# Rest keys and key mask as 32x32 products, and the last expert's outputs chunk by chunk

**Profiler page.** One profiled execution on the slowest core, in us unless ns is written; L12 is line 12 of the kernel. 1 busy time (PEld: TensorE's weight loads), 2 busy tenths in 40 slices (PEclk: granted clock), 3 DMA queues, 4 the chain that ended last, 5 costly groups with the idle time before them and its releaser, 6 DMA issues.

```text
span 509.1 us, 10566 instructions
## 1 busy us (share of the span) xinstructions
PE 466.2 (92%) x3770; PEld 262.9 (52%) x3770; DVE 350.2 (69%) x1117; ACT 284.7 (56%) x500; POOL 109.2 (21%) x147
## 2 busy tenths in 40 slices
PE   5999989999998999899999999999769889898995
PEld 2324433432445343254436884358748438795775
DVE  6989688699588889859786335176874226544786
ACT  2376437727825754753775456736344675448672
POOL 5710300040310030082002300360042240005210
PEclk9999999999999999999998998999869999899999
DMA  6693100000100000002000104010020410011000
GB/s 199 165 313 107 39 0 3 0 22 2 38 1 1 1 23 0 2 32 88 1 2 16 48 24 115 0 43 1 22 64 24 123 54 7 18 44 48 12 22 23
DMA packets 31978, 22.19 MB, mean 44 GB/s; under 512 B 5672, under 2 KB 28472, under 8 KB 31928
## 3 DMA queue, kind: packets, MB, share of 16 engines
q1 hardware_dynamic: 29528, 17.90, 12.1%
q0 software_dynamic: 1536, 3.15, 2.1%
q10 hardware_dynamic: 864, 0.47, 0.3%
HBM read 13.98 MB, written 7.54 MB: 42 GB/s over the span
## 4 chain that ended last, share of the span: by engine, by line
PE 59%; DVE 24%; ACT 12%; issue 3%; POOL 1%; DMA 1%; ACTq 0%; DVEq 0%; POOLq 0%
PE ps L1974 8%; DVE q_feat L1591 8%; PE ps L2035 5%; PE ps L2043 4%; ACT probs L956 4%; PE ps L2021 3%; PE ps L2018 3%; PE ps L1808 3%; PE ps L2074 2%; PE ps L1961 2%; PE ps L1962 2%; PE ps L2057 2%; PE ps L1964 2%; ACT L902 2%; PE ps L1963 2%
## 5 line engine op out<-in xcount | busy, mean ns | idle before, releaser
L1591 DVE TENSOR_REDUCE q_feat<-ps 128x6 f16<-128x924 f32 (+1 forms) x96 | 93.6, 1015 | 41.0 <-PE ps L2074 30.2
L956 ACT ACTIVATE probs<-ps 128x1024 f32<-128x1024 f32 x80 | 80.0, 1029 | 22.5 <-PE ps L2021 11.9
L1808 PE MATMUL ps<-ones,ident 128*128 128x512 f16 x171 | 48.7, 397 | 6.0 <-DVE minus_round L1187 4.7
L1974 PE MATMUL ps<-ew,hidden 128*128 x360 | 53.3, 296 | 0.0
L1974 PEld LDWEIGHTS ps<-ew,hidden 128*128 128x128 f32 x360 | 46.8, 204 | 1.9 <-issue 1.0
L1961 PE MATMUL ps<-tile_hot,eb_rows 128*128 128x128 f16 x180 | 40.8, 227 | 3.5 <-ACT slot_t L871 3.3
L871 ACT ACTIVATE slot_t<-ps 128x256 f16<-128x256 f16 x45 | 17.2, 383 | 43.1 <-PE ps L1948 43.1
L1962 PE MATMUL ps<-slot_t,ew_hi 128*128 128x128 f16 x180 | 41.0, 228 | 0.1
L722 POOL DMA_INDIRECT y_back<-slots_out,places x24 | 25.4, 1058 | 72.5 <-DMA slots_out<-hidden 66.0
L1964 PE MATMUL ps<-slot_t,ew_lo 128*128 128x128 f16 x180 | 40.8, 227 | 0.0
L1963 PE MATMUL ps<-slot_t,ew_hi 128*128 128x128 f16 x180 | 40.8, 227 | 0.0
(11 more groups left out here) (334 smaller groups left out, 1014.0 us busy)
## 6 DMA issues: line engine op xcount, KB each, us to landing
slot_rows<-slots_in SPq DMA_DIRECT2D x9, 256.0 KB, 3.4
slots_out<-hidden SPq DMA_DIRECT2D x9, 256.0 KB, 2.3
hidden<-moe_w_dram SPq DMA_DIRECT2D x1, 2048.0 KB, 10.5
slots_in<-slot_rows SPq DMA_DIRECT2D x2, 960.0 KB, 7.0
out_dram<-y_sum SPq DMA_DIRECT2D x4, 256.0 KB, 2.5
x_in<-x_dram SPq DMA_DIRECT2D x3, 256.0 KB, 2.9
slot_rows<-slots_in SPq DMA_DIRECT2D x3, 192.0 KB, 3.9
slots_out<-hidden SPq DMA_DIRECT2D x3, 192.0 KB, 2.1
```

Source lines behind the costliest of these rows:

```text
L956: nc.scalar.activation(probs[:, slot:slot + 2, :], bank(2 * (k % 2), 2).rearrange("p (c t) -> p c t", c=2), ACT.Exp).then_inc(exped[l].sem, 1)
L1591: nc.vector.tensor_reduce(shift[:, :, h0:h0 + n], scores.rearrange("p s (h k) -> p s h k", k=KEYS), AX_X, ALU.max, negate=True).then_inc(m ...
L1808: nc.tensor.matmul(bank(i), ident16[:], ones16[:].unsqueeze(1).broadcast_to([P, TILES, P]), start=True, stop=True)
L1974: mm = nc.tensor.matmul(slot_out_bank(m, k)[:, at:at + D], slot_hidden[:, k % 2, c], ew2_flat[:, c * D:][:, bass.ds(first_of[m, k], D)], s ...
```

**Old kernel.**

| what | value |
|---|---|
| time, median of 3 runs | 513.39 us (512.42 to 514.13) |
| the profiled execution's own time | 510.84 us |
| its span in the profile | 509.1 us |
| granted TensorE clock, mean | 0.976 of full speed |
| busy: PE, DVE, ACT, POOL | 92%, 69%, 56%, 21% |
| chain that ended last: PE, DVE, ACT | 59%, 24%, 12% |

**Computes.**

```
x = x + attention0(layernorm(x), ctx, ctx, mask)       # 16 heads of 8, 154 context keys, masked keys get -10000
x = x + bit_ffn(layernorm(x))                          # quantised linear, depthwise convolution, silu, linear
x = x + attention1(layernorm(x), ctx, ctx)             # as attention0 with projections Wq, Wk, Wv, Wo, no mask
x = x + experts(layernorm(x))                          # 8 experts of 128 -> 512 -> 128, the two nearest weighted

scores = einsum('bhqd,bhkd->bhqk', q, k) / sqrt(8)     # attention
out    = einsum('bhqk,bhkd->bhqd', softmax(scores), v)
```

**Patch.** The rest keys' scores are made by sixteen products of 32x32 where four products of 128x128 (with zeros off the diagonal blocks) stood. Within a group the head of number `j` keeps strip `j` of the partitions if the group is even and gets strip `j ^ 2` if it is odd, so that the eight products of two groups use eight different blocks of the array. Their values follow in the same way: one call handles two groups with eight 32x32 blocks, where each group had four products of 128 rows and 32 columns. The mask of a pair is added by eight 32x32 products where two of 128x128 stood; for the second bank they read a copy of the mask with exchanged partition halves, made by two DMA transfers for each sequence. ScalarE copies the rest keys in one instruction where it took four. The last expert's outputs go chunk by chunk over all four token tiles instead of tile by tile over all chunks.

```diff
+def rest_strip(h):
+    return h % PER_GROUP ^ 2 * (h // PER_GROUP % 2)
...
+            def exchange_halves(b):
+                wait(sp, masks, b, 2)
+                for half in range(2):
+                    to, at = (slice(h * P // 2, (h + 1) * P // 2) for h in (half, 1 - half))
+                    sp.dma_start(m_swapped[to], m_key[at, 0]).then_inc(swapped.sem, 16)
...
                 nc.scalar.activation(k_main[l][:], src[:, 0], ACT.Copy).then_inc(k_ready[l].sem, 1)
-                for j in range(PER_GROUP):
-                    quad = slice(QUAD * j, QUAD * (j + 1))
-                    nc.scalar.activation(k_rest[l][quad, :, quad], src[quad, 1, :, quad],
-                                         ACT.Copy).then_inc(k_ready[l].sem, 1)
+                nc.scalar.activation(k_rest[l][:], src[:, 1, :, 0:QUAD], ACT.Copy).then_inc(k_ready[l].sem, 1)
...
+            def last_outputs():
+                e = EXPERTS - 1
+                wait(pe, y_used, 0, TILES * (e - 1))
+                for c in range(CH):
+                    wait_lows(pe, CH * e + c)
+                    at = e % 2 * CH + c
+                    for t in range(TILES):
+                        dst = y_bank(e, t)[:, t * D:(t + 1) * D]
+                        g_high, g_low = (g[:, at, t * P:(t + 1) * P] for g in (dense_hi, dense_lo))
+                        nc.tensor.matmul(dst, g_high, ew2_hi(e)[:, c], start=(c == 0), stop=False)
+                        nc.tensor.matmul(dst, g_high, ew2_lo[:, e, c], start=False, stop=False)
+                        mm = nc.tensor.matmul(dst, g_low, ew2_hi(e)[:, c], start=False, stop=(c == CH - 1))
+                        if c == CH - 1:
+                            mm.then_inc(y_mm.sem, 1)
...
                     if j is None:
-                        mm = nc.tensor.matmul(dst, k_rest[l][:, g], q_op[:, g], start=True, stop=(l == 1))
+                        for h in range(PER_GROUP * g, PER_GROUP * (g + 1)):
+                            rows = slice(QUAD * (h % PER_GROUP), QUAD * (h % PER_GROUP + 1))
+                            copy = slice(QUAD * rest_strip(h), QUAD * (rest_strip(h) + 1))
+                            mm = nc.tensor.matmul(dst[copy, :], k_rest[l][rows, g], q_op[rows, g], start=True,
+                                                  stop=(l == 1), tile_position=(rows.start, copy.start))
...
                 if l == 0:
+                    if k == 0:
+                        wait(pe, swapped, b, 32)
                     for slot, (g, j) in enumerate(pair):
-                        mm = nc.tensor.matmul(bank(2 * (k % 2) + slot), mask_diag[:], m_key[:, int(j is None)],
-                                              start=False, stop=True)
+                        for q in range(PER_GROUP):
+                            r = q ^ 2 * slot
+                            rows, keys = (slice(QUAD * n, QUAD * (n + 1)) for n in (r, q))
+                            mask = m_key[rows, 1] if j is None else m_swapped[rows] if slot else m_key[rows, 0]
+                            mm = nc.tensor.matmul(bank(2 * (k % 2) + slot)[keys, :], mask_diag[rows, rows], mask,
+                                                  start=False, stop=True, tile_position=(rows.start, keys.start))
...
-            def weighted_rest(b, l, g):
-                wait(pe, exped[l], b, 1 if g < 2 else 6)
-                if g >= 2:
-                    wait(pe, o_out[l], b, g - 1)
...
-                for j in range(PER_GROUP):
-                    n = SCORE_ORDER.index((g, None))
-                    nc.tensor.matmul(bank(4 + g % 2)[QUAD * j:QUAD * (j + 1), :], v_rest[l][:, 4 * g + j, :],
-                                     probs[:, n % RING, :], start=True, stop=False, tile_position=(0, QUAD * j))
+            def weighted_rest(b, l, first):
+                wait(pe, exped[l], b, 6 if first else 1)
+                if first:
+                    wait(pe, o_out[l], b, 2)
...
+                for g in (first, first + 1):
+                    n = SCORE_ORDER.index((g, None))
+                    for j in range(PER_GROUP):
+                        h = PER_GROUP * g + j
+                        strip = QUAD * rest_strip(h)
+                        rows = slice(strip, strip + QUAD)
+                        nc.tensor.matmul(bank(4 + g % 2)[QUAD * j:QUAD * (j + 1), :], v_rest[l][rows, h, :],
+                                         probs[rows, n % RING, :], start=True, stop=False,
+                                         tile_position=(strip, QUAD * j))
...
                     score_pair(b, 1, 2)
                     weighted_rest(b, 1, 0)
                     score_pair(b, 1, 3)
-                    weighted_rest(b, 1, 1)
                     score_pair(b, 1, 4)
...
-                    weighted_rest(b, 1, 3)
                     score_pair(b, 1, 9)
+                    weighted_rest(b, 1, 2)
                     weighted_main(b, 1, 2)
...
-            expert_steps(range(2 * CH, CHUNKS), range(1, TILES * EXPERTS))
+            expert_steps(range(2 * CH, CHUNKS), range(1, TILES * (EXPERTS - 1)))
+            last_outputs()
```

More of the change, by code:

```diff
@@ L61, with heads_on_strip @@
                (2, None), (3, None), *((g, j) for g in (2, 3) for j in range(PER_GROUP))]
+def rest_strip(h):
+    return h % PER_GROUP ^ 2 * (h // PER_GROUP % 2)
+def heads_on_strip(t, j):
+    heads = [h for h in range(HEADS) if rest_strip(h) == j]
+    step = heads[1] - heads[0]
+    assert heads == [j, j + step, j + HEADS // 2, j + HEADS // 2 + step]
+    halves = t.rearrange("p (a h) f -> p a h f", a=2)
+    return halves[:, :, j:j + step + 1:step]
 CONV_BANKS = (4, 5, 4, 5)
@@ L241, in build @@
         m_key = sb("m_key", [P, 2, SEQ], F16)
+        m_swapped = sb("m_swapped", [P, SEQ], F16)
         k_blocks = [sb(f"k_blocks{l}", [P, HALF_HEADS, KEYS], F16) for l in range(2)]
@@ L247, in build @@
         k_main = [sb(f"k_main{l}", [P, GROUPS, P], F16) for l in range(2)]
-        k_rest = [sb(f"k_rest{l}", [P, GROUPS, P], F16) for l in range(2)]
+        k_rest = [sb(f"k_rest{l}", [P, GROUPS, QUAD], F16) for l in range(2)]
         v_main = [sb(f"v_main{l}", [P, HEADS, QUAD]) for l in range(2)]
@@ L418, in build @@
         s_memset = sem("s_operand_constants")
-        s_pool_set = sem("s_pool_memset")
         s_half = sem("s_half_blocks")
@@ L446, in build @@
         masks = sig("masks_converted", 2)
+        swapped = sig("mask_halves_exchanged", 32)
         kb_ready = [sig(f"k_blocks_ready{l}", 3) for l in range(2)]
@@ L450, in build @@
         kf_t = [sig(f"k_features_transposed{l}", 1) for l in range(2)]
-        k_ready = [sig(f"k_operands_ready{l}", 1 + PER_GROUP) for l in range(2)]
+        k_ready = [sig(f"k_operands_ready{l}", 2) for l in range(2)]
         kv_mm = sig("kv_projected", 1)
@@ L552, in load_x @@
                 sp.dma_start(x_of(b), x[b].rearrange("(t p) d -> p t d", p=P)).then_inc(x_loaded[b].sem, 16)
+            def exchange_halves(b):
[3 more added lines that the diff above has]
+                    sp.dma_start(m_swapped[to], m_key[at, 0]).then_inc(swapped.sem, 16)
             def load_keys(b):
                 if b:
-                    wait(sp, masks, b - 1, 2)
+                    exchange_halves(b - 1)
                     wait(sp, kf_ready[0], b - 1, 3)
@@ L633, in _ @@
                 load_x(b)
+            exchange_halves(BATCH - 1)
             load_slots(0)
@@ L655, in _ @@
             nc.gpsimd.memset(ones16[:], 1.0).then_inc(s_sort_pool, 1)
-            for t in k_rest:
-                nc.gpsimd.memset(t[:].rearrange("p a b -> p (a b)").bitcast(F32), 0.0).then_inc(s_pool_set, 1)
             nc.gpsimd.memset(v_main[0][:], 0.0).then_inc(s_pool_values, 1)
@@ L663, in _ @@
                 pool.wait_ge(s_pool_values, 3 + j)
-                nc.gpsimd.memset(v_rest[0][QUAD * j:QUAD * j + REST, j::PER_GROUP, HD:HD + 1],
+                nc.gpsimd.memset(heads_on_strip(v_rest[0][QUAD * j:QUAD * j + REST, :, HD:HD + 1], j),
                                  1.0).then_inc(s_pool_values, 1)
@@ L689, in set_second_values @@
                     then(nc.gpsimd.memset(k_feat[1][rows, 1, :, shift], 1.0))
-                    then(nc.gpsimd.memset(v_rest[1][rows, j::PER_GROUP, HD:HD + 1], 1.0))
+                    then(nc.gpsimd.memset(heads_on_strip(v_rest[1][rows, :, HD:HD + 1], j), 1.0))
                 assert made[0] == SECOND_VALUES
@@ L907, in k_operands @@
                 src = bank16(5 if l else 7).rearrange("p (c g k) -> p c g k", c=2, g=GROUPS)
-                if b == 0:
-                    act.wait_ge(s_pool_set, 2)
                 nc.scalar.activation(k_main[l][:], src[:, 0], ACT.Copy).then_inc(k_ready[l].sem, 1)
-                for j in range(PER_GROUP):
-                    quad = slice(QUAD * j, QUAD * (j + 1))
-                    nc.scalar.activation(k_rest[l][quad, :, quad], src[quad, 1, :, quad],
-                                         ACT.Copy).then_inc(k_ready[l].sem, 1)
```

(42 more changed lines are left out.)

**Predicted.** The prediction took TensorE to bound both attentions, with ScalarE's exponentials ending only some waits. Savings of 14 us (values), 4 us (masks) and 2 us (rest scores) made 20 us, of which 12 us counted: 501 us, range 491 to 511 us.

**Effect.** The kernel now needs 1.1% less time.

The changed kernel takes 507.26 us (503.63 to 508.07, four runs) beside 513.04 us of the kernel before, measured with it (four runs): a ratio of 0.9894, 95% interval 0.9861 to 0.9926. Three of its runs took 507.10 to 508.07 us at a granted clock of 0.963, the fourth 503.63 us at 0.969. Its profiled execution has a span of 505.7 us where the span before was 509.1 us.

A forecast was written before the change was run, and what follows sets the result against it.

The forecast's parts named there:

- two groups' rest values share the time of one: Attentions, rest values: two groups take 1.1 us instead of 2.0; 16 calls save about 14 us.
- a pair's mask falls from 0.55 to about 0.45 us: Masked attentions: eight small mask products take about 0.45 us instead of 0.55; 40 pairs save 4 us.
- the rest scores fall likewise: Attentions, rest scores: 32 records in 16 pairs save about 2 us.
- 20 us in all: TensorE's time in both attentions: rest values, masks and rest scores together save 20 us.
- eight small products as eight that follow each other every 0.06 us: Masks: small products cannot start at once; at the expert products' spacing with weight loads, eight take about 0.45 us.
- The rival that a small product with its weight load needs 0.1 us: Attentions' small products: a mask takes 0.8 us, for about 520 us in all; chance of slower 0.10.
- Its terms, 10 and 4 us more with nothing back: Slower case: 40 masks cost 10 us more, rest scores 4 us more, values' eight products give nothing back.
- 12 of the 20 us: Whole kernel: of the 20 us of TensorE's time saved, 12 us are counted as gain.
- the exponentials and some vector work: Attentions: ScalarE's exponentials pace some pairs and surrounding vector work stays, so 12 of 20 us count.
- The last expert's order: Kernel's end: reordering gains nothing or loses up to half a microsecond, as four 0.35 us sums follow the last chunk.

**Why the prediction had the direction and missed the size.**

**What was right: TensorE's savings, and their size only by luck.** The prediction said that two groups' rest values share the time of one (2.0 to 1.1 us), a pair's mask falls from 0.55 to about 0.45 us, and the rest scores fall likewise, 20 us in all. The trace after the change has 1.09 us for the values of two groups, 0.21 to 0.39 us for a mask and 0.41 us for the rest scores, which took 0.60 us before. Counted from the first product of each set to the start of what follows, without waits, the values take 31 us in sum before and 16 after, the masks 22 and 13, the rest scores 8 and 5: some 26 us less. The prediction priced eight small products as eight that follow each other every 0.06 us; by the records the eight start within 25 ns. TensorE's busy time fell by 19.5 us, and that this is near the forecast 20 us is luck: 13.5 us more of the span than before ran at half clock, which alone can add up to 7 us of busy time, an estimate. The rival that a small product with its weight load needs 0.1 us did not come true. Its 0.1 us was read from a score pair (0.32 us beside about 0.22 for one product), but that pair follows products of another shape, and the change of shape has a cost of its own (see the last section). Its terms, 10 and 4 us more with nothing back, also add up to 527 us and not to the 520 us given.

**What failed: how much of it reaches the end.** The prediction let 12 of the 20 us reach the end and named only the exponentials and some vector work as what keeps the rest; a fall of TensorE's clock stood in its sum at nothing. Measured were 5.8 us (513.04 to 507.26 us, ratio 0.9894, 0.9861 to 0.9926). The eight attentions did become 16.0 us shorter in sum. The main cause of the missing 6 us is TensorE's clock behind them: with the attentions shorter TensorE waits for VectorE (3.1 us in the opening stretch, 2.2 us for the choice of experts, 3.7 us for the next keys, where the kernel before waited 2.2), the granted clock then falls from 2.4 to 1.2 GHz, and the work that follows runs at half speed: sixteen output transposes took 3.34 and 3.41 us instead of 1.82 and 1.75. With 54 idle products put into these waits, ahead of one more rank choice and ahead of the last expert's outputs, the same kernel took 499.72 us, 0.9754 of the kernel before (0.9698 to 0.9809): some 7 us less than without them. A trace of that run shows full clock at all these places and 1.82 and 1.75 us for the transposes. In the traces 5.5 us of the difference arise at the filled places; 2.8 us more came at later places where the clock had fallen in one execution and not in the other.

By its ratio the run with idle products is 12.6 us faster than the kernel before, near the 12 us of the forecast. That too is partly luck: its profiled execution was at half clock for 13.7 us and that of the kernel before for 24.0 us. At like granted clocks the distance is smaller: at 0.985 and 0.986 two runs took 498.13 and 499.74 us, and one of the kernel before 506.97 us at 0.986; at 0.977 to 0.980 two took 499.70 and 500.38 us and five of the kernel before 509.57 to 512.34 us. No run put more idle products into the kernel before.

The kernel before showed how little room there was: VectorE was 69% busy and had 24% of the chain, and in the fourth attention VectorE's `chosen_any`, for which TensorE's next work waits, was done at 181.9 us and TensorE's last value products at 182.3 us. After the change these products ended at 176.6 us and `chosen_any` came at 178.8 us: part of the time taken from TensorE became a wait.

On the clock, the Trainium skill, "TensorE: Matmul & The Clock Gate", Part 1, says that "the default state is throttled, and activity releases the throttle". The trace agrees in that the granted clock was 0.76 from 206 to 220 us around a wait of 3.7 us and 1.00 with the wait filled; but a wait of 2.2 us near the end of the kernel before left it at 1.00, and one of the same length after the change did not, so a wait is a risk of a fall and not a sure one. (In the changed kernel itself a wait of 2.2 us for the rank choice was followed by a fall at 178.8 us, and another of 2.2 us at 263 us was not.)

**The waits themselves** took about as much. Behind the first, the fourth and the fifth attention the changed kernel loses 11.0 us of its lead on the kernel before; with the idle products it still loses 6.1 us there (3.5, 1.4 and 1.1). The chain of that run still goes from VectorE's `chosen_any` and `kv` into TensorE: a saving on TensorE ahead of these points is lost as far as TensorE already waits there. And of the some 26 us taken from TensorE only 16.0 us show in the length of the attentions. The second attentions met ScalarE: three of them take 13.1 us, and ten exponentials of 1.03 us with four copies of 0.6 us are already 12.7 us of ScalarE's time. So about 16 us were lost inside the attentions and in these waits, where the prediction let 8 us go to exponentials and vector work. The 6 us by which it undersized the savings hide most of this; what is left of the miss is the clock.

**The parts.** With only the rest values put back the kernel took 0.9968 of the time before (0.9937 to 0.9999): the values carry the larger part of the net gain. With only the masks put back it took 0.9834 (0.9779 to 0.9889), no slower than the whole change: the small mask products gave nothing net. With the masks put back TensorE idled 0.2 us in the opening stretch instead of 3.1, and 1.1 us for the rank choice instead of 2.2, and the clock fell at neither place: the time that they freed had become idle time in which the clock fell. With the clock held as well the masks put back gave 0.9827 (0.9785 to 0.9870). How much the small masks are worth at a full clock lies between nothing and 6 us; the traces say 2 to 3. What the rest scores, the new order of the value calls and the single copy of the rest keys are worth, each alone, no run shows.

**The last expert's order.** The prediction gave it nothing to half a microsecond of loss, because four sums would follow the last chunk together. From the first of its 48 products to the end the kernel before took 5.87 us; with the new order and full clock it took 6.14 us, alike in three runs (with the idle products, with the masks put back, and with both). The start is set in both by VectorE's sum of an earlier expert. So the new order loses 0.3 us. The changed kernel's own profile has 7.2 us there, as its 48 products take 4.2 us at the fallen clock instead of 2.8. The forecast of this part was right.

**What to carry to other kernels.**

When work is taken from TensorE, look for what it will wait for next and how long: a wait on another engine can lower TensorE's clock, and then the work behind the wait pays for the time saved ahead of it. Products that nobody reads, put into such waits and sized to their length, gave back as much (5.5 us at the places themselves, 7 us in the time) as the change alone had brought (5.8 us). The kernel before already had 171 of them, and none in the waits that the change made longer: when the work between them changes, such products have to be placed anew. Test the parts of a change apart, as one part can spend what another earns.

**What the runs showed of the hardware.**

Small products on different blocks of the array run together even where different row strips write different partitions of one bank: eight 32x32 products of 512 columns, started within 25 ns, took 0.21 us in the chain behind eight of the same shape, about what one product of 512 columns takes in the expert steps (0.22 us). The Trainium skill, "TensorEngine Tiling (Array Packing)", Key Properties, says that different tiles can load weights and multiply in parallel; the trace agrees with these 0.21 us.

A change of the products' shape costs time, some 0.12 us each as an estimate from these differences: a mask set takes 0.34 us behind a score pair of 32x128 and 0.21 us behind the rest scores of its own shape. In the kernel before two masks of 128x128 took 0.55 us behind a score pair of 32x128 and 0.43 us behind rest scores of 128x128. The same section of that page of the Trainium skill says that changing the tiling mode drains the engine; the trace agrees in that each change has this cost, though it doesn't show the drain itself.
